# The weights' scale from sums of squares made by ScalarE instead of VectorE's maximum

**Profile.** The page is one execution under the profiler, slowest core; times in us unless marked ns, Lnnn a source line. Parts: engine busy times, 40 slices in busy tenths (PEclk is TensorE's granted clock), DMA queues, the critical chain, the costliest instruction groups (busy, mean ns, idle before and its releaser), DMA issues.

```text
span 891.4 us, 23195 instructions
## 1 busy us (share of the span) xinstructions
PE 797.1 (89%) x6536; PEld 690.9 (78%) x6537; DVE 609.2 (68%) x1695; ACT 371.4 (42%) x744; POOL 505.7 (57%) x505
## 2 busy tenths in 40 slices
PE   7897788898764299999999999999999999899993
PEld 6676666666644299999999899989899898789982
DVE  5899988888988665656666565666476575466652
ACT  2675665664652143333343333333243343333330
POOL 4324878877876744545555454465465454454554
PEclk9999898789875599999999999999999999999997
DMA  6354475385453632323333223233233233233221
GB/s 167 108 169 149 135 252 179 129 256 179 130 186 132 225 105 86 113 75 108 99 89 108 75 82 97 73 106 100 59 106 92 67 111 97 56 113 95 82 66 53
DMA packets 76846, 105.02 MB, mean 118 GB/s; under 512 B 20206, under 2 KB 59246, under 8 KB 76786
## 3 DMA queue, kind: packets, MB, share of 16 engines
q1 hardware_dynamic: 56434, 52.63, 21.2%
q0 software_dynamic: 19776, 50.63, 16.5%
q10 hardware_dynamic: 576, 1.07, 0.3%
HBM read 61.50 MB, written 46.45 MB: 121 GB/s over the span
## 4 chain that ended last, share of the span: by engine, by line
PE 52%; DVE 19%; DMA 13%; issue 9%; POOL 3%; ACT 1%; SPq 1%; DVEq 1%; POOLq 1%; ACTq 0%
PE bank L1463 10%; PE bank L1465 10%; PE bank L1464 10%; PE bank L1490 5%; PE bank L1491 5%; PE bank L1492 5%; DMA wst<-in_L_ffn_W_dram 5%; DMA xs<-out_dram,yidx 4%; DVE wmax L1036 3%; DVE wall L1052 3%; PE bank L1450 3%; DMA out_dram<-xs,yidx 2%; DVE uu L918 2%; POOL disp L589 1%; DVE x1s L921 1%
## 5 line engine op out<-in xcount | busy, mean ns | idle before, releaser
L1463 PE MATMUL bank<-rows,wall 128*128 128x256 f16 (+1 forms) x1136 | 299.2, 268 | 3.5 <-DVE xs L1235 3.5
L1464 PE MATMUL bank<-rows,wall 128*128 128x256 f16 (+1 forms) x1136 | 299.1, 268 | 0.0
L1465 PE MATMUL bank<-rows,wall 128*128 128x256 f16 (+1 forms) x1136 | 299.1, 268 | 0.0
L651 POOL DMA_INDIRECT out_dram<-xs,yidx x128 | 129.4, 1011 | 156.3 <-DVE xs L1251 137.5
L790 ACT ACTIVATE exh<-xs 128x512 f16<-128x512 f32 (+1 forms) x142 | 86.4, 609 | 298.9 <-DVE xs L1235 298.9
L642 POOL DMA_INDIRECT xs<-out_dram,yidx x128 | 135.0, 1055 | 74.8 <-DMA out_dram<-xs,yidx 37.6
L589 POOL DMA_INDIRECT disp<-rows,idx x128 | 134.1, 1048 | 52.6 <-issue 41.9
L1251 DVE SCALAR_TENSOR_TENSOR xs<-bank,gate,xs 128x256 f32<-128x256 f32 (+1 forms) x142 | 66.0, 469 | 127.0 <-DMA xs<-out_dram,yidx 104.2
L1490 PE MATMUL bank<-wall,exh 128*128 x540 | 147.3, 273 | 0.5
L1491 PE MATMUL bank<-wall,exh 128*128 x540 | 147.3, 273 | 0.0
L1492 PE MATMUL bank<-wall,uu 128*128 x540 | 147.2, 273 | 0.0
(11 more groups left out here) (206 smaller groups left out, 1179.9 us busy)
## 6 DMA issues: line engine op xcount, KB each, us to landing
wst<-in_L_ffn_W_dram SPq DMA_DIRECT2D x24, 512.0 KB
x1s<-disp SPq DMA_DIRECT2D x36, 260.0 KB, 2.9
xs<-in_x_dram SPq DMA_DIRECT2D x16, 512.0 KB, 4.9
out_dram<-x1s SPq DMA_DIRECT2D x16, 512.0 KB, 5.4
whs<-disp SPq DMA_DIRECT2D x28, 260.0 KB
adjs<-in_adj_dram SPq DMA_DIRECT2D x16, 128.0 KB, 5.2
disp<-rows,idx POOLq DMA_INDIRECT x128, 4.3
xs<-out_dram,yidx POOLq DMA_INDIRECT x128, 2.8
```

Source lines behind the costliest of these rows:

```text
L651: v.indirect_dma_start(out_rows, bass.IndirectOffsetOnAxis(ap=tokens_of(t)[:, j:j + 1], axis=0), yr[t % 2][:, j, :], None, bounds_check=T - 1,
L1463: v.matmul(dst, hi, xh[:, k, :], start=(k == 0), stop=False)
L1464: v.matmul(dst, hi, xl[:, k, :], start=False, stop=False)
L1465: last = v.matmul(dst, lo, xh[:, k, :], start=False, stop=(k == KD - 1))
```

**Timings so far.**

- Time, median of 3 runs: 895.38 us (893.37 to 896.79)
- Profiled execution, own time: 893.17 us
- Profiled execution, span: 891.4 us
- Routing stage in the span: 0 to about 306 us
- Busy share of the span: PE, PEld, DVE, ACT, POOL: 89%, 78%, 68%, 42%, 57%
- DVE busy from 117 to 150 us (33 us): 29.67 us
- ACT busy from 117 to 150 us: 20.40 us
- Mean granted clock of TensorE, share of full speed: 0.933

**Computes.**

```python
def gnn(h, adj, W, a):                       # h = layernorm(x)
    Wh = einsum('bsi,io->bso', h, W)
    e = leaky_relu(Wh @ a[:256] + swapaxes(Wh @ a[256:], 1, 2), 0.2)
    att = softmax(where(adj > 0.5, e, -9e15), axis=1)
    return elu(einsum('bst,bto->bso', att, Wh))

def ffn(xt, Wg, bg, W1, W3, W2):             # xt = layernorm(x)
    top_vals, top_idx = top_k(xt @ Wg + bg, 2)
    gate = scatter(softmax(top_vals), top_idx)
    return sum(gate[:, e] * ((silu(xt @ W1[e]) * (xt @ W3[e])) @ W2[e]) for e in range(8))

x = x + gnn(layernorm(x), adj, W, a)
x = x + ffn(layernorm(x), Wg, bg, W1, W3, W2)
```

**Change tried.** VectorE's maximum (weights_max) is taken out. ScalarE makes, for each of the three matrices, the sum of squares for each partition with an accumulating activation; the squares themselves are written over the place of the high part in wall. ScalarE does that behind the second norm of its even step, for expert 0 in step -1. The way over DRAM stays, with the sums in place of the maxima; VectorE still takes the maximum over the partitions, and the power of two is made from it in one more link of its chain.

```diff
@@ -434,12 +433,12 @@
                 sp.dma_start(adjs[g.slot2][:], adj_v[bass.ds(g.number, 1)].rearrange("a s b t -> (a s) b t"))\
                     .then_inc(adj_loaded[g.slot2], 16)
 
-            def spread_wmax(it):
-
-                sp.wait_ge(wmax_ready, it + 1)
-                sp.dma_start(wtop.rearrange("a (p m) -> (a p) m", p=P), wmax[:]).then_inc(wtop_stored, 16)
+            def spread_wsq(it):
+
+                sp.wait_ge(wsq_ready, 3 * (it + 1))
+                sp.dma_start(wtop.rearrange("a (p m) -> (a p) m", p=P), wsq[:]).then_inc(wtop_stored, 16)
                 wait_apart(sp, wtop_stored, 16 * it + 16)
-                after(sp, wmaxa_ready, it)
+                after(sp, wnorms_ready, it)
                 sp.dma_start(wtops[:].rearrange("p q m -> p (q m)"), wtop.to_broadcast([P, P * 3])).then_inc(wtop_loaded, 16)
 
             def store_x1(g):
@@ -458,7 +457,7 @@
                 if Group(q, k - 2).exists(NG):
                     store_x1(Group(q, k - 2))
                 if scaled_here(k) and here.exists(NG):
-                    spread_wmax(here.pair)
+                    spread_wsq(here.pair)
                 if k == -1:
                     load_weights(0)
                 if k % 2 == 0 and k > 0 and here.exists(NG):
@@ -721,6 +720,13 @@
                 act.wait_ge(dlt_ready, g.pair + 1)
                 v.activation(exd[:], dlt[:], ACT.Exp).then_inc(exd_ready, 1)
 
+            def weights_squares(e, m):
+
+                act.wait_ge(w_loaded, 48 * (e + 1))
+                after(act, wtop_stored, 16 * e)
+                v.activation(wall[:, bass.ds(e * WE + 2 * m * WM, WM)], wst[:, m, :], ACT.Square, scale=2.0 ** -32,
+                             accum_out=wsq[:, m:m + 1]).then_inc(wsq_ready, 1)
+
             def split_weights(e, m):
                 act.wait_ge(wscale_ready, e + 1)
                 v.activation(wall[:, bass.ds(e * WE + 2 * m * WM, WM)], wst[:, m, :], ACT.Copy,
@@ -755,6 +761,12 @@
                     norm2(old, 1)
                     norm2(old, 2)
                     norm2(old, 3)
+                if k == -1:
+                    for m in range(3):
+                        weights_squares(0, m)
+                if k % 2 == 0 and k > 0 and here.exists(NG):
+                    for m in range(3):
+                        weights_squares(here.pair, m)
                 if scaled_here(k) and here.exists(NG):
                     split_weights(here.pair, 0)
                     split_weights(here.pair, 1)
@@ -856,7 +868,7 @@
 
             c1, c2, cv = Chain(dve, chain1, G), Chain(dve, chain2, G + 1), Chain(dve, chainv, 4)
             c3, c4, c5, cw = (Chain(dve, chain3, 2), Chain(dve, chain4, 12), Chain(dve, chain5, 5),
-                              Chain(dve, chainw, 2))
+                              Chain(dve, chainw, 3))
 
             def stats1(g, j):
                 if j == 0:
@@ -1030,21 +1042,17 @@
                         v.tensor_reduce(idx[g.pair_slot][k][:], pick[k][:], AX_X, ALU.add).then_inc(meta_ready, 1)
                 c5.end()
 
-            def weights_max(it):
-                dve.wait_ge(w_loaded, 48 * (it + 1))
-                after(dve, wtop_stored, 16 * it)
-                v.tensor_reduce(wmax[:], wst[:], AX_X, ALU.max, apply_absolute_value=True).then_inc(wmax_ready, 1)
-
             def weights_scale(it):
 
                 cw.begin(it)
                 dve.wait_ge(wtop_loaded, 16 * (it + 1))
-                v.tensor_reduce(wmaxa[:], wtops[:].rearrange("p q m -> p m q"), AX_X, ALU.max).then_inc(wmaxa_ready, 1)
-                dve.wait_ge(wmaxa_ready, it + 1)
-                cw.link(v.tensor_scalar(ebits[:], wmaxa[:].bitcast(I32), 0x7F800000, None, ALU.bitwise_and))
-                cw.link(v.tensor_scalar(ebf[:], ebits[:], 27.0 * 2 ** 23, None, ALU.max))
-                v.tensor_scalar(sbits[:, bass.ds(it, 1), :].rearrange("p a b -> p (a b)"), ebf[:], -1.0,
-                                268.0 * 2 ** 23, ALU.mult, ALU.add).then_inc(wscale_ready, 1)
+                v.tensor_reduce(wnorms[:], wtops[:].rearrange("p q m -> p m q"), AX_X, ALU.max).then_inc(wnorms_ready, 1)
+                dve.wait_ge(wnorms_ready, it + 1)
+                cw.link(v.tensor_scalar(ebits[:], wnorms[:].bitcast(I32), 0x7F800000, None, ALU.bitwise_and))
+                cw.link(v.tensor_scalar(ebits[:], ebits[:], 3.0 * 2 ** 23, 0.5, ALU.add, ALU.mult))
+                cw.link(v.tensor_scalar(ebits[:], ebits[:], 0x7F800000, None, ALU.bitwise_and))
+                v.tensor_scalar(sbits[:, bass.ds(it, 1), :].rearrange("p a b -> p (a b)"), ebits[:], -1.0,
+                                174.0 * 2 ** 23, ALU.mult, ALU.add).then_inc(wscale_ready, 1)
                 cw.end()
 
             def weights_low(it, m):
@@ -1105,8 +1113,6 @@
                 norm_variances(after_next, back)
                 if k == -2:
                     score_columns()
-                if k == -1:
-                    weights_max(0)
                 if front.exists(NG):
                     diagonal(front)
                 if odd and Group(q, k - 3).exists(NG):
@@ -1114,8 +1120,6 @@
                 if scaled_here(k) and here.exists(NG):
                     weights_low(here.pair, 0)
                     weights_low(here.pair, 1)
-                if not odd and k > 0 and here.exists(NG):
-                    weights_max(here.pair)
                 if here.known and here.number == NG:
                     inverse_scales()
```

More of the change, by code:

```diff
@@ L162, in gat_moe_kernel @@
         wst = sb("wst", [P, 3, WM])
-        wmax = sb("wmax", [P, 3])
-        wmaxa = sb("wmaxa", [P, 3])
+        wsq = sb("wsq", [P, 3])
+        wnorms = sb("wnorms", [P, 3])
         wtops = sb("wtops", [P, P, 3])
@@ L167, in gat_moe_kernel @@
         sbits = sb("sbits", [P, NE, 3], I32)
-        ebf = sb("ebf", [P, 3])
         hsum = sb("hsum", [P, NE])
@@ L337, in gat_moe_kernel @@
         w_loaded = sem("w_loaded")
-        wmax_ready = sem("wmax_ready")
-        wmaxa_ready = sem("wmaxa_ready")
+        wsq_ready = sem("wsq_ready")
+        wnorms_ready = sem("wnorms_ready")
         wtop_stored = sem("wtop_stored")
```

**Effect.** Slower: a run takes 0.56% more time than it did.

| | before | after |
|---|---|---|
| Time, median of 17 runs each | 895.38 us (892.01 to 901.50) | 900.37 us (895.12 to 907.31) |
| Ratio | | 1.0056, 95% interval 1.0035 to 1.0078 |
| Profiled execution, own time; span | 893.17; 891.4 us | 895.91; 894.2 us |
| First matmul of the expert stage starts at | 303.84 us | 306.52 us |
| DVE busy, whole span | 609.2 us | 584.4 us |

The change makes the kernel slower by about 5 us, a third of what was forecast, although it takes 25 us of work off VectorE. The profiled execution is one of the quicker of its kernel: it is 2.7 us longer than the profiled one of the kernel before, and all of these 2.7 us are there when the expert stage begins.

What follows compares the result with a forecast made beforehand. The routing loop, closed by the weights' transfer and then ScalarE's chain to VectorE's inverse, was taken as the bound: 7 x 2.2 = 15.4 us, plus 7 x 0.2, plus about a microsecond, less overlaps, about 16 us: 911 us, range 899 to 920.

Steps and rivals of the forecast that it cites:

- about a microsecond: Start of the routing stage: the first squares hold up ScalarE, adding about a microsecond to the kernel.
- that is 9.1 us after landing, against 6.9 now: Routing loop: ScalarE's operations from weights' landing sum to 9.1 us against 6.9, putting VectorE's inverse 2.2 us later.
- 7 times 2.2 us: Routing loop: the inverse of the softmax sums comes 2.2 us later in each of seven rounds, 15.4 us in all.
- The weights land no sooner: Routing loop: the next expert's weights don't land sooner, because the same low part still frees their buffer.
- The freed VectorE time becomes idle time: Routing loop: the 3.35 us maximum and 1.69 us wait taken off VectorE seven times become idle time.
- VectorE's work kept its length: Routing loop: VectorE's work from the inverse to the next low part stays a full 17 us.
- The extra link of the scale chain: Routing loop: one more link in the scale chain costs 0.2 us in each of seven rounds.
- The rival: Routing loop: weights land over 3 us earlier, exponentials 1.3 us earlier per round, 886 us; chance of over 0.5% faster 0.13.

**Why the direction was right and the size three times too large.**

The kernel got slower by 0.56% (895.38 to 900.37 us, ratio 1.0056, 1.0035 to 1.0078). The forecast was 911 us, with 899 to 920 us as its range: the median lies inside the range, but the change is a third of the forecast, and most of the forecast stood on a term that is nearly absent. That the direction and the range came out right is in good part luck: the slowdown comes from the term that the forecast held small.

**Main cause of the outcome.** The scale of expert 0 comes 3.9 us later. VectorE's maximum used to start at 14.1 us, without a wait for the weights, and ended at 17.5. ScalarE's squares stand behind its last projection and turned copy of that step, start at 18.9 and end at 22.0. A store to DRAM and a load back hang on them (2.6 and 5.0 us), and VectorE, which before found the values there at 25.8 us, stands 4.4 us and takes them at 29.7. With this first round alone done by squares, and the others by the maximum, the kernel took 903.8 us against 898.7 us for the kernel before beside it (ratio 1.0052, 1.0033 to 1.0071); with the first round alone by the maximum, and the others by squares, it took 899.4 us (ratio 1.0001, 0.9977 to 1.0026). The loss is made in the one round that the forecast put at "about a microsecond"; that term was sized too small by 3 us.

**The step that failed: "that is 9.1 us after landing, against 6.9 now".** The prediction added the durations of ScalarE's operations between the landing of the weights and VectorE's reciprocal: three squares with their reads, two exponentials, three copies, four short exponentials with their reads. The list of operations was right, and they do run in that order with no gap. The sum was wrong: measured, it is 7.06 us. Operations that follow each other on ScalarE start about 0.1 us before the one ahead has ended, the accumulator's reads among them, so that a read of 0.19 us costs 0.10 us. Three squares with their reads took 3.1 us where 4.0 were set, four short exponentials with their reads 1.5 where 2.1 were set, two large ones 1.1 for 1.35, the three copies 1.3 for 1.7. That makes 0.16 us more than before in this round and 1.85 us in all seven, not 2.2 us in each, and 7 times 2.2 us were the main term of the sum. The profile before had the evidence: three high parts of 1.138 us each made 3.2 us of busy time, not 3.4, and four large exponentials of 0.674 us made 2.6 us, not 2.7.

The Trainium skill, "Perfetto Trace Analysis", section "Optimizing Scalar/DVE Operations", says of profiled durations that "the write-acknowledgement half overlaps with the next instruction". This case's trace agrees: copies of 0.59 and 0.48 us start 0.48 and 0.36 us apart.

**Steps that held.** The weights land no sooner, in the main: from the first issue to the first square or maximum, six rounds of the loop took 50.4 us before and 48.7 us after. The freed VectorE time becomes idle time: its busy time fell by 25 us and the loop didn't get shorter. From the reciprocal to the next issue of the weights, VectorE's work kept its length, 17.85 us before and 17.88 us after in the round at 124 us. The extra link of the scale chain costs its 0.2 us: from the maximum over the partitions to the power of two it takes 1.31 us for expert 0, against 1.12 us.

**What was missed about the freed time.** The prediction held ScalarE's squares to be the one thing in VectorE's way. With squares of 64 columns instead of 1024 in the seven rounds of the loop the kernel still took 900.6 us (ratio 1.0019, 0.9998 to 1.0039). Besides the squares there is the load of x, which is issued when VectorE is done with the older group and lands about 6 us later; and there is the small store of the sums, up to 6.5 us under way in that kernel behind the load of x and the store of the first residual. In one round of the changed kernel VectorE waits 0.95 us for TensorE at 119.7 us, 1.93 us for x at 122.1 us and 1.19 us for ScalarE at 126.7 us, so that taking one wait away leaves room for another to grow. With half the load of x left out as well it took 895.2 us (ratio 0.9938, 0.9910 to 0.9965); since that changes the routing too, the gain can't be put down to the load alone. The largest wait of the changed kernel, that for TensorE (8.5 us from 76 to 242 us, and 8.8 us from 76 to 245 us in the last kernel), was left alone by every run. What holds the loop in the end, and how much of it is TensorE at its lower granted clock, stays open.

**The rival.** It had the weights landing over 3 us earlier, with 886 us. In six rounds together they landed 1.7 us earlier after their issue, 1.3 us of it in one round, and neither the changed kernel nor one with a part of the change came near 886 us.

**What to carry to other kernels.**

A chain on one engine is priced by the distances between the starts of its operations, not by their durations; where a row has several of one kind back to back, with nothing of another kind between them, its busy total divided by the count is nearer than the mean duration. When work moves to another engine in a loop, look at the first round by itself: there the engine's order and the slack differ, and a delay there is carried on where the loop has little slack to take it up (4.0 us at the first expert's last low part were still 2.6 us at the last expert's). Before counting freed time as gain, ask which transfers and round trips have been landing just ahead of the need, for they are the next wait.

**What the runs showed of the hardware that was not expected.**

- ScalarE: an accumulator's read (0.19 us in the profile) puts the next operation off by 0.10 us. Squares of 1.04 us with a read between them start 1.04 us apart: the read starts 0.94 us after its square, and the next square 0.10 us after the read. Squares with immediate scale took 1.046 us each, high parts of the same size whose scale is read from a tile 1.137 us; the two differ in their function as well.
- The store of 128 x 3 sums (1.5 KB) to DRAM took 2.56 us at the start of the changed kernel, and 5.88 us at 155.49 us in the loop of the kernel with short squares, where it went out while 512 KB of x were still being loaded and 512 KB of the first residual stored; the weights had landed by then.
- The changed kernel's runs spread from 895.12 us, at a mean granted TensorE clock of 0.937 of full speed, to 907.31 us at 0.920. The profiled execution has the lower level of 1.2 GHz in several stretches of the routing stage, for 6.8 us from 107.5 us on and for 10.2 us from 148.5 us on among them, and full speed (2.4 GHz) from 312.3 to 882.3 us.
